# Handing W and x in transposed, and giving the table five column chunks in place of four and a score group

### Which function is being tuned?

```python
h_all = jnp.einsum('nf,rof->rno', x, W).reshape(r, n, h, d)
h_src = h_all[edge_type, src]
h_dst = h_all[edge_type, dst]
scores = jnp.einsum('ehd,hd->eh', h_src, attn_src) + jnp.einsum('ehd,hd->eh', h_dst, attn_dst)
scores = jnp.where(scores > 0, scores, NEG_SLOPE * scores)
amax = jnp.maximum(jax.ops.segment_max(scores, dst, num_segments=n), 0.0)
w = jnp.exp(scores - amax[dst])
denom = jax.ops.segment_sum(w, dst, num_segments=n) + 1e-12
w = w / denom[dst]
out = jax.ops.segment_sum(h_src * w[..., None], dst, num_segments=n)
...
x = _layernorm(x + out, axis=-1)
```

### What does the change do?

The host hands in x transposed (256x3125) and W transposed, with its columns ordered: first heads 0 to 6 of all types (four groups of 448), then head 7 of all types (256). TensorE turns neither. VectorE multiplies the transposed W by the attention vectors and reduces over the 32 values of each head, which gives 128 score columns; they stand behind the 256 columns of head 7, and the five chunks of a tile have 448, 448, 448, 448 and 384 columns. The first six tiles run their four main chunks first. Their last chunks follow, go to a buffer of their own and are stored apart, after tile 6, as pieces of 41 floats; their main parts are stored as pieces of 231 floats. Later tiles store whole rows. x in its own order is read for the residual while tiles 14 to 20 are formed. TensorE runs eight products on ones at the start. The side work on the edges moves to tiles 6 to 14. GpSimd's gathers wait for the last remainder of the scores and not for their store.

```diff
-WC = P + 2 * H // 2
+MAIN = H - 1
+HCOLS = 2 * MAIN * D
+ACOL = 4 * HCOLS
+SCOL = ACOL + R * D
+WCOLS = SCOL + 2 * R * H
+PART = MAIN * HD
+EARLY = 6
+XH = 8
+XG = 5
+WARM = 8
...
-        INDEX_AT, TURN_AT, ENDS_AT = (4, 5), 7, 8
+        INDEX_AT, TURN_AT, ENDS_AT = (9, 10), 13, 14
...
+            def load_xT(q):
+                lo, hi = q * XG * P, min((q + 1) * XG * P, N)
+                if q >= 2:
+                    sp.wait_ge(xt_lo, XG * (q - 1))
+                sp.dma_start(xf[:, q % 2, :, 0:hi - lo], xT[:, lo:hi].rearrange("(k p) n -> p k n", p=P)).then_inc(xt_in[q + 1], 16)
...
+            def store_tail(n):
+                sp.wait_ge(t_out, n + 1)
                 sp.wait_ge(ssrc_out, n + 1)
...
+                sp.dma_start(table[n * P * R:(n + 1) * P * R, :].rearrange("(p r) c -> p r c", r=R)[:, :, PART:TROW], tails[:, n, :, :]).then_inc(t_st, 16)
...
             for n in range(WINDOWS):
+                if n == WINDOWS - 1:
+                    store_scores(n - 4)
                 store_table(n)
-                if n == 3:
+                if n == EARLY:
+                    for e in range(EARLY):
+                        store_tail(e)
+                if n in (6, 10):
+                    load_xT(n // 4 + 1)
...
+                if 14 <= n < 20:
+                    load_xres(n - 14)
...
-            pool.wait_ge(sdst_st, 5 * 16)
+            pool.wait_ge(sd_low, WINDOWS)
+            pool.wait_ge(xres_in, 7 * 16)
...
+            pe.wait_ge(ones_made, 1)
+            for _ in range(WARM):
+                nc.tensor.matmul(psH[3][:, :], ones_b[:, 0:P], ones_b[:, :], start=True, stop=True)
+            for n in range(EARLY):
+                for c in range(4):
+                    chunk(n, c)
+                if n == 2:
+                    test_order()
+            pe.wait_ge(ws_lo, 1)
+            pe.wait_ge(wt_lo, 10)
+            for n in range(EARLY):
+                chunk_tail(n)
...
+            for n in range(EARLY, WINDOWS):
+                chunk_tail(n)
+                for c in range(4):
+                    chunk(n, c)
...
+                keep_tail(n)
                 keep_chunk(n, 0)
                 if n + 2 < WINDOWS:
                     keep_x(n + 2)
...
+            for c in range(5):
+                if c == 4:
+                    low_W(4)
+                for a in range(2):
+                    products(c, a)
+                for a in range(2):
+                    score_columns(c, a)
+                low_x(c + 2)
```

More of the change, by code:

```diff
@@ L137, in gnn_kernel @@
         build = ExitStack()
[L138 to L143, removed]
+        ones = sb("ones", [LANES, 1], c=build)
+        ones_b = sb("ones_b", [P, 512], BF16, build)
+        attn_b = sb("attn_b", [P, 2, F], c=build)
+        wsc = sb("wsc", [P, KT, 2, R, H], c=build)
+        WS = [sb(f"WS{l}", [P, KT, WCOLS], F32R, build) for l in "hl"]
+        xh = sb("xh", [P, XH, KT, P], F32R, build)
+        xlo = sb("xlo", [P, XH, KT, P], F32R, build)
+        xf = sb("xf", [P, 2, KT, XG * P], c=build)
         sdr = sb("sdr", [P, 2, RH], c=build)
@@ L160, in gnn_kernel @@
         glast = sb("glast", [LANES, 2], c=build)
-        cmp = sb("cmp", [LANES, 2, STEPS], c=build)
+        cmp = sb("cmp", [LANES, 2, STEPS], BF16, build)
         gcol = sb("gcol", [HALF, 2], I32, build)
-        recS = sb("recS", [HALF, 2, REC], c=build)
         ends = sb("ends", [HALF, 2, 2, H], c=build)
+        hbuf = sb("hbuf", [P, HB, R, TROW], c=build)
+        raw = ExitStack()
+        Wf = sb("Wf", [P, KT, SCOL], c=raw)
+        prod = sb("prod", [P, 2, KT, HCOLS], c=raw)
+        raw.close()
         sort = ExitStack()
@@ L178, in gnn_kernel @@
         sort.close()
-        xT = sb("xT", [P, 3, 2, KT, P], F32R, build)
-        hbuf = sb("hbuf", [P, HB, R, TROW], c=build)
+        recE = sb("recE", [LANES, 2, REC], c=build)
+        recS = sb("recS", [HALF, 2, REC], c=build)
+        tails = sb("tails", [P, EARLY, R, TROW - PART], c=build)
         sdo = sb("sdo", [P, WINDOWS, 3, RH], BF16, build)
@@ L244, in gnn_kernel @@
         pads, dst_in, edges_in, attn_in = sem("pads"), sem("dst_in"), sem("edges_in"), sem("attn_in")
[L245 to L248, removed]
+        w_in = [sem(f"w_in{c}") for c in range(6)]
+        xt_in = [sem(f"xt_in{c}") for c in range(WINDOWS // XG + 1)]
+        xres_in = sem("xres_in")
+        ones_made, consts0, consts, cols, xpad = sem("ones_made"), sem("consts0"), sem("consts"), sem("cols"), sem("xpad")
+        wt_hi, wt_lo, prod_made, wsc_made, ws_hi, ws_lo = sem("wt_hi"), sem("wt_lo"), sem("prod_made"), sem("wsc_made"), sem("ws_hi"), sem("ws_lo")
         dstF_made, last_made, cmp_made, cnt_mm = sem("dstF_made"), sem("last_made"), sem("cmp_made"), sem("cnt_mm")
@@ L281, in gnn_kernel, with tail_of @@
         SLOT_STEPS = -(-GROUPS // RING) + 1
-        INDEX_AT, TURN_AT, ENDS_AT = (4, 5), 7, 8
+        INDEX_AT, TURN_AT, ENDS_AT = (9, 10), 13, 14
+        cols_of = lambda c: slice(c * HCOLS, (c + 1) * HCOLS) if c < 4 else slice(ACOL, SCOL)
+        def tail_of(n):
+            return tails[:, n, :, :] if n < EARLY else hbuf[:, n % HB, :, PART:TROW]
         def stored(n):
-            return [(h_st[z], 16 * (-(-(n - z) // HB) + (1 if n == WINDOWS and z == (WINDOWS - 1) % HB else 0))) for z in range(HB)]
+            return [(t_st, 16 * EARLY)] + [(h_st[z], 16 * (-(-(n - z) // HB) + (1 if n == WINDOWS and z == (WINDOWS - 1) % HB else 0))) for z in ((n + k) % HB for k in range(HB))]
         @block.sync
@@ L301, in _, with store_records @@
             sp.dma_start(nxt[SPRAY:FULL, :], dst[FULL * 2 * GE:FULL * 2 * GE + 2].rearrange("(g e) -> g e", g=1)).then_inc(dst_in, 16)
-            for r in range(R):
-                sp.dma_start(Wnat[:, 2 * r:2 * r + 2, :], W[r].rearrange("(a o) f -> o a f", a=2)).then_inc(w_in[r], 16)
+            load_xT(1)
+            sp.wait_ge(pads, 4)
             load_edges(srcE, src, edges_in)
             load_edges(typE, etype, edges_in)
-            sp.wait_ge(rec_made, 11)
-            sp.dma_start(rec_d.rearrange("(q j) c -> q (j c)", j=2), recE[:, :, :].rearrange("q j c -> q (j c)")).then_inc(rec_out, 16)
+            def store_records():
+                sp.wait_ge(rec_made, 11)
+                sp.dma_start(rec_d.rearrange("(q j) c -> q (j c)", j=2), recE[:, :, :].rearrange("q j c -> q (j c)")).then_inc(rec_out, 16)
@@ L310, in store_table @@
             def store_table(n):
                 sp.wait_ge(h_out, 4 * n + 4)
+                c = slice(0, TROW if n >= EARLY else PART)
+                if n >= EARLY:
+                    sp.wait_ge(t_out, n + 1)
+                    sp.wait_ge(ssrc_out, n + 1)
+                for lo, hi in ((0, P),) if n < WINDOWS - 1 else ((0, TAIL_SPRAY), (TAIL_SPRAY, TAIL)):
+                    rows = table[n * P * R + lo * R:n * P * R + hi * R, :]
+                    if n >= EARLY:
+                        sp.dma_start(rows.rearrange("(p r) c -> p (r c)", r=R), hbuf[lo:hi, n % HB, :, :].rearrange("p r c -> p (r c)")).then_inc(h_st[n % HB], 16)
+                    else:
+                        sp.dma_start(rows.rearrange("(p r) c -> p r c", r=R)[:, :, 0:PART], hbuf[lo:hi, n % HB, :, 0:PART]).then_inc(h_st[n % HB], 16)
@@ L312, in store_table @@
+            def store_tail(n):
+                sp.wait_ge(t_out, n + 1)
                 sp.wait_ge(ssrc_out, n + 1)
-                for lo, hi in ((0, P),) if n < WINDOWS - 1 else ((0, TAIL_SPRAY), (TAIL_SPRAY, TAIL)):
-                    sp.dma_start(table[n * P * R + lo * R:n * P * R + hi * R, :].rearrange("(p r) c -> p (r c)", r=R),
-                                 hbuf[lo:hi, n % HB, :, :].rearrange("p r c -> p (r c)")).then_inc(h_st[n % HB], 16)
+                sp.dma_start(table[n * P * R:(n + 1) * P * R, :].rearrange("(p r) c -> p r c", r=R)[:, :, PART:TROW], tails[:, n, :, :]).then_inc(t_st, 16)
@@ L349, in _ @@
             for n in range(WINDOWS):
+                if n == WINDOWS - 1:
+                    store_scores(n - 4)
                 store_table(n)
-                if n == 3:
-                    store_rows()
-                if n == 9:
+                if n == EARLY:
[3 more added lines that the diff above has]
+                    load_xT(n // 4 + 1)
+                if n == 16:
+                    sp.wait_ge(xpad, 1)
+                    load_xT(4)
+                if n == 9:
+                    store_records()
+                if n == 12:
+                    store_rows()
+                if 14 <= n < 20:
+                    load_xres(n - 14)
+                if n == 20:
+                    sp.wait_ge(pads, 5)
+                    sp.dma_start(xres[0:TAIL, WINDOWS - 1, :], x[(WINDOWS - 1) * P:N, :]).then_inc(xres_in, 16)
+                if n == 16:
                     sp.wait_ge(rows_out, 6 * 16)
@@ L358, in _ @@
                         load_masks(b)
-                if n % 5 == 4:
+                if n % 5 == 4 and n < WINDOWS - 1:
                     store_scores(n - 4)
```

(183 more changed lines are left out.)

98 lines of the change are left out of this document (43 added, 55 removed).

### Where does the old version spend its time?

The page is one execution under the profiler, slowest core; times in us unless marked ns, Lnnn a source line. Parts: engine busy times, 40 slices in busy tenths (PEclk is TensorE's granted clock), DMA queues, the critical chain, the costliest instruction groups (busy, mean ns, idle before and its releaser), DMA issues.

```text
span 744.3 us, 13143 instructions
## 1 busy us (share of the span) xinstructions
PE 573.0 (77%) x2918; PEld 404.2 (54%) x2918; DVE 496.9 (67%) x1427; ACT 350.8 (47%) x1157; POOL 415.7 (56%) x468
## 2 busy tenths in 40 slices
PE   4999999999248777777778877777787777786660
PEld 4788888888124454545445544555454555454440
DVE  4642311111156887797869998878887888898895
ACT  2444444444403545545546555446454456455442
POOL 0100000000377777777777777777777777777793
PEclk9999999999756999999989999999999999999886
DMA  9555494443566777666776777676666776774113
GB/s 282 155 207 188 169 306 199 177 177 161 139 174 164 187 187 191 178 172 188 194 185 163 185 191 193 183 195 175 170 188 186 189 199 175 169 196 118 35 40 133
DMA packets 76888, 131.43 MB, mean 177 GB/s; under 512 B 44179, under 2 KB 52920, under 8 KB 73587
## 3 DMA queue, kind: packets, MB, share of 16 engines
q1 hardware_dynamic: 53348, 71.35, 30.0%
q0 software_dynamic: 19168, 55.52, 29.4%
q10 hardware_dynamic: 4294, 3.73, 1.6%
HBM read 97.44 MB, written 33.11 MB: 175 GB/s over the span
## 4 chain that ended last, share of the span: by engine, by line
POOL 28%; PE 28%; issue 23%; DVE 9%; DMA 7%; ACT 1%; POOLq 1%; DVEq 1%; SPq 0%; ACTq 0%
POOL G L480 28%; PE psH L572 19%; DMA G<-table,idx 6%; PE psH L707 4%; DVE M L1224 2%; PE psE L562 2%; POOLq L476 1%; DMA Wnat<-in_W 1%; PE psH L542 1%; DVE st L1268 1%; DVE accW L1243 1%; DVE ohT L1141 1%; PE psX L551 1%; DMA sdst_d<-sdo 1%; PE psE L675 1%
## 5 line engine op out<-in xcount | busy, mean ns | idle before, releaser
L480 POOL DMA_INDIRECT G<-table,idx x392 | 376.5, 961 | 283.4 <-DMA sdst_d<-sdo 164.0
L707 PE MATMUL psH<-M,onehot 128*128 128x264 f32 x880 | 256.1, 420 | 70.1 <-DVE M L1224 68.9
L707 PEld LDWEIGHTS psH<-M,onehot 128*128 128x128 f32 x880 | 165.3, 202 | 120.9 <-issue 55.6
L798 ACT ACTIVATE apart<-iota_f,negslot 128x128 f32<-128x128 f32 x440 | 151.9, 393 | 9.2 <-DMA sdst_d<-sdo 5.6
L1224 DVE TENSOR_TENSOR M<-G,psH 128x528 f32<-128x528 f32 x220 | 151.5, 696 | 0.5 <-PE psH L698 0.4
L572 PE MATMUL psH<-WTh,xT 128*128 128x512 f32 x400 | 137.3, 405 | 0.0
L1243 DVE TENSOR_TENSOR accW<-psH,accW 128x264 f32 x220 | 94.6, 430 | 33.3 <-PE psH L707 24.0
L772 ACT COPY hbuf<-psH 128x512 f32<-128x512 f32 x100 | 58.8, 588 | 88.7 <-PE psH L572 88.7
L806 ACT ACTIVATE onehot<-apart 128x256 f32<-128x256 f32 x220 | 88.2, 401 | 5.8 <-PE psH L707 5.8
L572 PEld LDWEIGHTS psH<-WTh,xT 128*128 128x128 f32 x400 | 75.3, 188 | 16.2 <-issue 0.2
L838 ACT COPY ssx<-G 128x16 f32 x220 | 30.1, 204 | 107.9 <-POOLq L471 90.2
(11 more groups left out here) (173 smaller groups left out, 476.1 us busy)
## 6 DMA issues: line engine op xcount, KB each, us to landing
table<-hbuf SPq DMA_DIRECT2D x24, 1088.0 KB, 4.1
drow<-dst_d SPq DMA_DIRECT2D x22, 640.0 KB, 6.6
sdw<-sdst_d SPq DMA_DIRECT2D x220, 48.0 KB
typ<-typ_d SPq DMA_DIRECT2D x44, 160.0 KB
G<-table,idx POOLq DMA_INDIRECT x392
msk<-mask_d SPq DMA_DIRECT2D x22, 160.0 KB
xres<-in_x ACTq DMA_DIRECT2D x6, 512.0 KB, 9.3
Wnat<-in_W SPq DMA_DIRECT2D x8, 256.0 KB, 10.2
```

The lines of the kernel that those rows point to most:

```text
L480: nc.gpsimd.indirect_dma_start(G[:, g % RING, t, :], None, table, bass.IndirectOffsetOnAxis(ap=idx[:, g, t:t + 1], axis=0)).then_inc(gath[ ...
L707: mm = nc.tensor.matmul(psP[s % 2][:, 0:ROW], onehot[:, s % HOTS, t, :], M[:, s % MSGS, t, :], start=t == 0, stop=t == T - 1)
L798: a_ = nc.scalar.activation(apart[:, s % 2, t, :], iota_f[:, :], ACT.Abs, bias=negslot[:, s, t:t + 1])
```

### How long did it take before?

| what | value |
|---|---|
| time, median of 3 | 746.31 us (745.51 to 746.57) |
| time of the profiled execution | 746.03 us |
| its span | 744.3 us |
| PE busy | 573.0 us (77%) |
| DVE busy | 496.9 us (67%) |
| ACT busy | 350.8 us (47%) |
| POOL busy | 415.7 us (56%) |
| DMA over the span | 131.43 MB, mean 177 GB/s |
| POOL idle before its gathers, for the store of the scores | 164.0 us |

### Faster or slower?

The edit saved 2.5% of the run time.

| | kernel before | changed kernel |
|---|---|---|
| time, median of 4 | 745.91 us (744.72 to 746.57) | 726.92 us (726.14 to 727.70) |
| span of the profiled execution | 744.3 us | 724.5 us |
| end of the last table product | 189.63 us | 171.67 us |
| first gather | 196.51 us | 177.11 us |
| from the first gather to the end | 547.8 us | 547.4 us |

The ratio is 0.9752, with a 95% interval of 0.9733 to 0.9771: 2.5% faster. The medians differ by 19.0 us. The last row of the table says where to look: in the two profiled executions the second stage takes the same time within 0.4 us, and the first gather comes 19.4 us earlier.

The account below looks back on a forecast made before the run. TensorE was taken to bound the kernel up to the first gather. 19 - 4 + 11 = 26 us earlier, 1 us more at the gathers, less 3 to 4 us for the tails: net about 24 us, 722 us, range 712 to 733.

Parts of the forecast that it names:

- TensorE bounds the first stage and the later stage shifts whole: Up to the first gather TensorE sets the pace; the later stage, paced by gathers, messages and sums, should shift whole.
- A tile falls by 0.43 us to 6.1 us, 11 us in all, as each product carries 22 ns beside its columns: Table tiles: products estimated at 209 and 182 ns, 5.01 + 1.09 = 6.1 us a tile, 11 us less over 25 tiles.
- The first chunk starts at about 7 us, and waits give back 4 us: 15 us net: Kernel start: without turning W and first x, 19 us earlier; waits for W and VectorE's work give back some 4 us.
- Gathers freed from the score store: 1 us: Handoff to the gathers: no wait for the last score store, 1 us more gained, as the table store must still land.
- The tails' small pieces delay the x load for tile 10, 3 to 4 us: Tail stores of six tiles: 6,144 pieces hold 16 engines for 16 us; the x load queues behind them, costing 3 to 4 us.
- the halving: The x load for tile 10 is wanted about 7 us before landing; half of that was taken as loss, 3 to 4 us.
- The strongest way to a slower kernel, late loads and stores stopping several buffers in turn: First stage: stores and late loads stop ScalarE for several buffers, 30 us instead of 4, ending at 749 us; slower 0.03.

### Why was the prediction right, and where its terms were off?

The prediction said 722 us, 712 to 733; the kernel took 726.92 us against 745.91 us before. Direction and range were right, the likeliest time was 5 us too low.

That the time came so close is luck in part, as errors of opposite sign met: the tiles gave 2.3 us more than forecast, and the losses at the start and at one stall were about 3.5 and 2.5 us larger.

The main cause of the gain is that TensorE, which sets the pace of the first stage, finished the table 18.0 us earlier (last product at 171.67 us in place of 189.63 us), and that has two parts of like size. One is the tile: 6.00 us in place of 6.53 us, 13.3 us over 25 tiles. The other is the start: the first chunk of the table began at 7.77 us in place of 25.96 us, as nothing had to be turned and the first load was smaller. From the end of that load (10.39 us) to the first score products (25.07 us) the old start spent 14.7 us on turns, their split into high part and remainder, and VectorE's work between them; that is most of the 18.2 us. A stall of TensorE near 70 us, where a load of x came late, gave back some 6 us: with that load issued ahead of the small stores the kernel took 719.25 us. With the start put back to 25.96 us by extra products on ones (work of no use to the result), the kernel took 740.31 us, 13.4 us more than the changed kernel (its first gather came 15.3 us later). With the start put back and the stall removed, it took 735.14 us, still 10.6 us less than the kernel before: that is the tile's net part.

- *TensorE bounds the first stage and the later stage shifts whole.* Right. With two turns of 128x128 put back in each of 19 tiles a steady tile took 0.24 us more, 4.6 us over the 19, the first gather came 5.3 us later and the kernel took 3.6 us more. From the first gather to the end it took 547.8 us before and 547.4 us after; over the variants that leave this stage alone it was 545.7 to 547.4 us.
- *A tile falls by 0.43 us to 6.1 us, 11 us in all, as each product carries 22 ns beside its columns.* Mis-sized: 6.00 us and 13.3 us. The 22 ns are no fixed price. Products of 512, 448, 384 and 256 columns took 237, 206, 175 and 118 ns, 0.46 ns a column with nothing fixed; at 128 columns, where that would be 59 ns, a product took 103 ns. The old group of 128 score columns paid these 44 ns six times a tile, 0.26 us. With the fifth chunk cut again into 256 and 128 columns it took 1.33 us in place of 1.05 us, and the kernel 732.48 us. Of the 0.53 us a tile, the two turns are 0.22 us, and merging the scores into a wide chunk is most of the rest.
- *The first chunk starts at about 7 us, and waits give back 4 us: 15 us net.* The 7 us were right (7.77). The give-back is the step that was too small: 4.8 us up to tile 2, and about 2.7 us more, which the sum left out: TensorE's small products for the edge lists between the chunks, slower pieces beside them, and 0.9 us because the old start of 25.96 us already had the first tile's score products behind it. Two parts of the 4.8 us show in the runs. The products on ones ended 2.54 us before the first chunk, and the first 12 products took 5.2 us (7.77 to 12.93 us) where 2.4 us is the full pace. With 40 products on ones in place of 8 TensorE stayed busy and had the full pace, and from the first chunk to tile 2 it took 11.8 us in place of 14.7 us. The other 1.9 us, over the 9.9 us of two tiles, are short waits for W's parts and the wait of tile 2 for VectorE, which had its check of the destinations and its first score columns to do ahead of tile 2's remainder of x. In the run with 40 products, a first chunk 4.3 us later made tile 2 1.5 us later, the first gather 2.75 us and the kernel 1.9 us, so a part of the early first chunk had bought nothing.
- *Gathers freed from the score store: 1 us.* Right in kind, 1.4 us (5.44 us from the last product to the first gather, 6.88 us before).
- *The tails' small pieces delay the x load for tile 10, 3 to 4 us.* The right mechanism, mis-sized. The engine time of the pieces was priced well: 43 ns a piece forecast, 39 ns measured, 15 us on 16 engines, and the load landed 17 us after the first of the small stores was issued. ScalarE stood in front of it for 8.76 us (about 7 us forecast), and half of that reached TensorE, 4.2 us, as the halving had it. What was missing is the clock: after these 4.2 us of idling TensorE ran nine products at a granted clock of 0.52, and the stall cost 6.0 us in the trace. SyncE was busy for 8.03 us issuing the six stores, so the load left only at 64.55 us; as the engines were full of pieces up to about 70 us, no run tells what the late issue added. Issuing the load before the stores made the kernel 7.7 us faster, with the first gather 6.4 us earlier.
- *The strongest way to a slower kernel, late loads and stores stopping several buffers in turn.* It stayed at that one stall; later waits of ScalarE for table stores (5.1 us in all) never reached TensorE.

Worked out again with measured terms: 18.2 us for the first chunk and 13.3 us for the tiles, less 4.8, 6.0 and 2.7 us, is 18.0 us, and the handoff from the last product to the gathers adds 1.4 us: the first gather is 19.4 us earlier.

What stays open: what sets the 103 ns of a product of 128 columns, and the up to 1.7 us by which the second stage differed between runs of variants that do not touch it.

### What carries over to other kernels?

Count matrix work by the number of narrow products as well as by columns: six products of 128 columns cost nearly as much here as six of 256, so a narrow group is best attached to a wide one. When a start is made earlier, follow the second and third consumer too: the first chunk came 18 us earlier, but half-rate products and another engine's order took 4.8 us of it back by tile 2. Follow the chain's last step with a look at the idle time: it pointed at a small list load that VectorE had waited for only 0.32 us. Put a load that an in-order engine will need ahead of many-piece stores in the issuing queue; moving one line was worth 7.7 us, 1% of this kernel.

### What did the runs show of the hardware?

A store in small pieces was slow in the DMA engines, and SyncE was slow to issue it. The six tails are 6,144 pieces of 164 bytes. DMA in the changed kernel, 60 to 71 us:

```profile
DMA packets 6065, 1.25 MB, mean 114 GB/s; under 512 B 5953, under 2 KB 5953, under 8 KB 6064
...
q1 hardware_dynamic: 6064, 1.25, 134.2%
```

The engines were full (134% of 16 engines as recorded) and moved 1.25 MB in 11 us, while the stretch from 70.0 to 74.4 us ran at 328 GB/s. By 134.2% of 16 x 11 us over 6,064 a piece took 39 ns. The Trainium skill, "DMA: Bandwidth & Descriptors", section "Specifications", asks for at least 512 bytes a transfer for full rate; these rows agree. What was not expected is SyncE's part: 8.03 us for issuing six stores, 0.5 to 2.2 us each, where a store of whole rows mostly took 0.32 to 0.36 us of issue. That is not shown to be the pieces' own price: behind them, with the engines still full, the x load took 1.77 us to issue (0.41 us is the median of four such loads) and a store of whole rows 0.95 us.

A short idle of TensorE cost more than itself here: 4.2 us of waiting were followed by 3.4 us at a granted clock of 0.52. And the granted clock of the profile can be silent on it: in the first 13 us it stands at 1.00 while products of 448 columns start 375 ns apart, which is the level of 1.2 GHz; in the run with 40 products on ones they started 204 ns apart.
